# A cross-attention and expert feed-forward block: the attention stage rewritten, and gelu reading PSUM in pieces with its bias

### What is the reference?

```python
# attention, for each batch
s = (c @ w_c + b_c)[:, :, None] + (q @ w_q + b_q)[:, None, :] + einsum('bcd,bqd,d->bcq', c, q, w_cq) + b_cq
a = softmax(s, axis=2)
c2q_att = einsum('bcq,bqd->bcd', a, q)
b_att = softmax(max(s, axis=2), axis=1)
q2c_att = einsum('bc,bcd->bd', b_att, c)[:, None, :]
x = x + concat([c, c2q_att, c * c2q_att, c * q2c_att]) @ W_l.T + b_l
# feed-forward: 8 experts, expert e has tokens 8e to 8e+7 of each batch, F = 512
h = gelu(layernorm(x) @ W1[e] + b1[e])
x = x + h @ W2[e] + b2[e]
```

### What was edited?

The inputs become one tensor, with each transfer's block contiguous in it, and qT comes in four transfers (two before). A group's tokens are arranged so that one transpose of `a` (128x128) serves two tiles, and attention's second matmul takes 64 rows and 64 columns at a time. `cT` and its products stay in token order; the linear layer reads an expert's tokens from them with a step of eight elements. The maxima over a batch are taken from a transpose of `m`, made diagonal, and subtracted by matmuls that accumulate on the masked maxima in PSUM; the sum over the rows gives q2c transposed at once. b_l enters by a matmul of one row. ScalarE runs a one-column Exp and a one-column Gelu ahead of the real ones. VectorE's and PE's orders change, and warm-ups are 38 of 64 columns. In the feed-forward `add_b1` is gone: gelu reads PSUM in four pieces, with b1 as its bias, and the second layer waits piece by piece.

```diff
 # loads
+            for g in range(NG):
+                load_qT(g)
 # ScalarE
+            def enter(function):
+                nc.scalar.activation(scrap[:], ones[:, 0:1], function)._wait_ge(ones_ready, 1)
             def exp_rows(n):
+                nc.scalar.activation(bw[:, half(n), :].rearrange("p t h -> p (t h)"), Q_m,
+                                     ACT.Exp)._wait_ge(msub_done, n + 1).then_inc(bw_ready, 1)
             def copy_a(g):
-                nc.scalar.activation(aT[:, toks(g)], psA[:, 0:GT], ACT.Copy)._wait_ge(at_done, g + 1).then_inc(at_copied[g], 1)
+                nc.scalar.activation(aT[:, g, :], psA[:, 0:P], ACT.Copy)._wait_ge(at_done, g + 1).then_inc(at_copied, 1)
             def gelu(e):
-                nc.scalar.activation(h[:, e, :, :], hb[:, e, :, :], ACT.Gelu_apprx_tanh)._wait_ge(hb_ready, e + 1).then_inc(h_ready, 1)
+                for f in range(FC):
+                    b1 = B_B1 + e * FC + f
+                    piece = nc.scalar.activation(h[:, e, f, :], psH[e % 3][:, f * P:(f + 1) * P], ACT.Gelu_apprx_tanh,
+                                                 bias=later[:, b1:b1 + 1])
+                    if f == 0:
+                        piece._wait_ge(ffn1_done, e + 1)
+                    piece.then_inc(h_ready, 1)
+            enter(ACT.Exp)
             scale_q(0)
...
+            enter(ACT.Gelu_apprx_tanh)
             copy_c2q(2)
 # VectorE
             mean_var(0)
+            add_eps(0)
             moments(1)
-            add_eps(0)
-            moments(2)
             mean_var(1)
-            mean_var(2)
             add_eps(1)
             normalise(0)
-            moments(3)
+            moments(2)
+            mean_var(2)
             add_eps(2)
             normalise(1)
...
-            def add_b1(e):
+            def batch_max(n):
+                nc.vector.reduce_max(nbmax[:, n, :], psM[n][0:HT, 0:P].rearrange("t (h k) -> t h k", h=2), AX_X,
+                                     negate=True)._wait_ge(mt_done, n + 1).then_inc(nbmax_done, 1)
 # TensorE
             def warm_up(n):
-                    nc.tensor.matmul(psW, ones[:], ones[:], start=True, stop=True)
+                    nc.tensor.matmul(psW, ones[:], ones[:, 0:T], start=True, stop=True)
+            def sub_max(n):
+                for b in range(2):
+                    last = nc.tensor.matmul(Q_m[b * T:(b + 1) * T], ones[0:HT, 0:T], spread[:, n, b, :, :].rearrange("k t h -> k (t h)"),
+                                            start=False, stop=True, skip_group_check=True)
...
             def sum_rows(n):
+                nc.tensor.matmul(Q_den, ones[:], bw[:, half(n), :].rearrange("p t h -> p (t h)"), start=True,
+                                 stop=True)._wait_ge(bw_ready, n + 1)
                 for t in range(HT):
+                    last = nc.tensor.matmul(Q_rows[:, 2 * t:2 * t + 2], c[:, n * HT + t, :], bw[:, n * HT + t, :], start=True, stop=True)
             def attend(g):
+                for b in range(2):
+                    for t in range(TILES):
+                        k = slice(t * T, (t + 1) * T)
+                        last = nc.tensor.matmul(psC2[t][:, b * T:(b + 1) * T], q[k, g, b, :],
+                                                aT[k, g, b * T:(b + 1) * T], start=True, stop=True)
+            def bias_l(p):
+                nc.tensor.matmul(psZ[p][:, 0:2 * D].rearrange("p (e d) -> p e d", e=2), ones[0:1, :],
+                                 later[0:1, B_BL:B_BL + D].unsqueeze(1).to_broadcast([1, 2, D]),
+                                 start=True, stop=False, skip_group_check=True)
             def lin(p, n, feature):
                 for i in range(2):
-                    last = nc.tensor.matmul(psZ[p][:, i * D:(i + 1) * D], feature[:, 2 * p + i, :],
+                    last = nc.tensor.matmul(psZ[p][:, i * D:(i + 1) * D], expert(feature, 2 * p + i),
             def ffn2(e):
-                pe.wait_ge(h_ready, e + 1)
                 for f in range(FC):
+                    last._wait_ge(h_ready, FC * e + f + 1)
 # TensorE, order
-            warm_up(18)
+            warm_up(20)
             transpose_c(0)
             warm_up(4)
             score_columns(0)
+            warm_up(4)
+            scores(0)
             score_columns(1)
             transpose_c(1)
             warm_up(4)
-            scores(0)
-            warm_up(2)
             scores(1)
-            warm_up(2)
             transpose_c(2)
             score_columns(2)
+            warm_up(4)
+            transpose_a(0)
+            transpose_m(0)
+            mask_rows(0)
+            warm_up(2)
+            scores(2)
             transpose_c(3)
...
             ffn1(1)
+            transpose_x2n(3)
+            ffn2(0)
             ffn1(2)
+            transpose_x2n(4)
+            ffn2(1)
             ffn1(3)
-            ffn2(0)
-            ffn2(1)
-            transpose_x2n(3)
             ffn2(2)
-            transpose_x2n(4)
             ffn1(4)
+            ffn2(3)
             ffn1(5)
+            ffn2(4)
             ffn1(6)
+            ffn2(5)
             ffn1(7)
-            ffn2(3)
-            ffn2(4)
-            ffn2(5)
             ffn2(6)
             ffn2(7)
```

More of the change, by code:

```diff
@@ L35, with offsets @@
 B_WL, B_BL, B_B1, B_COLS = 0, 4 * D, 5 * D, 5 * D + E * FC
+def offsets(NT):
+    sizes = (("x", P * NT * D), ("qT", D * NT * P), ("first", P * A_COLS), ("later", P * B_COLS), ("q", P * NT * D),
+             ("xe", P * E * D), ("b2", E * D), ("w", E * P * 2 * FC * P))
+    at, end = {}, 0
+    for name, size in sizes:
+        at[name] = end
+        end += size
+    at["end"] = end
+    return at
 def build(nc, NT):
@@ L40, in build, with piece @@
     HT = NT // 2
-    LAST = NG - 1
     assert NT * P == E * P and NG == 4
[L43 to L50, removed]
+    at = offsets(NT)
+    all_d = nc.dram_tensor("all", [at["end"]], F32, kind="ExternalInput").ap()
     out_d = nc.dram_tensor("out", [P, E, D], F32, kind="ExternalOutput").ap()
+    def piece(name, n, cols):
+        start = at[name] + n * P * cols
+        return all_d[start:start + P * cols].rearrange("(p k) -> p k", k=cols)
     with ExitStack() as es:
@@ L99, in build @@
         bsum = sb("bsum", [P, 1])
-        own = sb("own", [P, 2])
         nmax = sb("nmax", [P, NT])
@@ L135, in build @@
         stored = sem("stored")
[L136 to L148, removed]
@@ new lines, in build @@
+        ct_done, ct_copied, s_done, nmax_ready, exp_done = sem("ct_done"), sem("ct_copied"), sem("s_done"), sem("nmax_ready"), sem("exp_done")
+        qc_ready = [sem(f"qc_ready{n}") for n in range(NG)]
+        invden_done, a_ready, at_done, at_copied = sem("invden_done"), sem("a_ready"), sem("at_done"), sem("at_copied")
+        c2q_done, c2q_copied, c_c2q_ready = sem("c2q_done"), sem("c2q_copied"), sem("c_c2q_ready")
+        m_ready, mt_done, nbmax_done, spread_ready = sem("m_ready"), sem("mt_done"), sem("nbmax_done"), sem("spread_ready")
@@ L174, in part_of, with expert, batches, q2c_of @@
             return e if e < 2 else e // 2 + 1
[L176 to L186, removed]
+        def expert(feature, e):
+            return feature[:].rearrange("p (r e) -> p r e", e=E)[:, :, e]
+        def batches(feature, b0, b1):
+            return feature[:, b0 * T:b1 * T].rearrange("p (b k) -> p b k", k=T)
+        def q2c_of(b0, b1):
+            return q2c[:].rearrange("p t h -> p (t h)")[:, b0:b1].unsqueeze(2).to_broadcast([D, b1 - b0, T])
         block = es.enter_context(nc.Block())
@@ L191, in _, with load_qT @@
         def _(sp):
-            def load_x(g):
-                sp.dma_start(x[:, tiles(g), :], x_d[:, tiles(g), :]).then_inc(x_in[g], 16)
             def load_w(e):
[L196 to L208, removed]
+                sp.dma_start(w[:, e, :, :].rearrange("p l f -> p (l f)"), piece("w", e, 2 * FC * P)).then_inc(w_in[e], 16)
+            def load_qT(g):
+                sp.dma_start(qT[:, toks(g)], piece("qT", g, GT)).then_inc(qT_in[g], 16)
+            for g in range(NG):
+                sp.dma_start(x[:, tiles(g), :].rearrange("p t d -> p (t d)"), piece("x", g, TILES * D)).then_inc(x_in[g], 16)
+            sp.dma_start(first[:], piece("first", 0, A_COLS)).then_inc(first_in, 16)
+            for g in range(NG):
+                load_qT(g)
+            sp.dma_start(later[:], piece("later", 0, B_COLS)).then_inc(later_in, 16)
+            sp.dma_start(q[:].rearrange("p g h d -> p (g h d)"), piece("q", 0, NT * D)).then_inc(q_in, 16)
+            sp.dma_start(xe[:].rearrange("p e d -> p (e d)"), piece("xe", 0, E * D)).then_inc(xe_in, 16)
             load_w(0)
             load_w(1)
-            sp.dma_start(b2[:].rearrange("p e d -> p (e d)"), b2_d.to_broadcast([P, E * D])).then_inc(b2_in, 16)
+            sp.dma_start(b2[:].rearrange("p e d -> p (e d)"),
+                         all_d[at["b2"]:at["b2"] + E * D].unsqueeze(0).to_broadcast([P, E * D])).then_inc(b2_in, 16)
             for e in range(2, E):
@@ L252, in scale_q @@
```

(170 more changed lines are left out.)

339 lines of the change are left out of this document (142 added, 197 removed).

### What does the profiler show before the change?

One profiled execution on the slowest core, in us unless ns is written; L12 is line 12 of the kernel. 1 busy time (PEld: TensorE's weight loads), 2 busy tenths in 40 slices (PEclk: granted clock), 3 DMA queues, 4 the chain that ended last, 5 costly groups with the idle time before them and its releaser, 6 DMA issues.

```text
span 48.5 us, 1200 instructions; the slowest of 8 cores (47.9 to 48.5 us)
## 1 busy us (share of the span) xinstructions
PE 44.4 (92%) x376; PEld 40.7 (84%) x376; DVE 29.5 (61%) x116; ACT 17.8 (37%) x48; POOL 17.2 (36%) x32
## 2 busy tenths in 40 slices
PE   0899999899999999999999999999999999999910
PEld 0899998878779689896888999869999999999900
DVE  0014069950782776669991899899988257834220
ACT  0000004943539749357300001239985307650000
POOL 2300019687032130399075147769394000000000
PEclk9999999999999999999999999999999999999999
DMA  0192798889989999999989600000000300003221
GB/s 0 43 167 75 221 273 107 183 305 320 311 260 294 291 375 423 416 385 358 274 274 331 230 30 0 0 0 0 0 0 0 108 14 0 0 0 108 97 65 54
DMA packets 3460, 7.75 MB, mean 160 GB/s; under 512 B 512, under 2 KB 1664, under 8 KB 3456
## 3 DMA queue, kind: packets, MB, share of 16 engines
q1 hardware_dynamic: 3456, 7.69, 52.9%
HBM read 7.16 MB, written 0.52 MB: 159 GB/s over the span
## 4 chain that ended last, share of the span: by engine, by line
PE 92%; issue 2%; DVE 1%; POOL 0%; DVEq 0%; POOLq 0%
PE bank L618 24%; PE bank L702 16%; PE bank L764 16%; PE bank L776 15%; PE bank L696 4%; PE bank L647 3%; PE bank L627 3%; PE bank L637 3%; PE bank L659 2%; PE bank L748 2%; PE bank L682 2%; PE bank L669 2%; PE bank L675 1%; DVE y L517 1%; POOL ones L226 0%
## 5 line engine op out<-in xcount | busy, mean ns | idle before, releaser
L618 PE MATMUL bank<-ones 128*128 128x128 f32 x70 | 12.2, 337 | 1.4 <-POOL ones L226 1.4
L618 PEld LDWEIGHTS bank<-ones 128*128 128x128 f32 x70 | 11.2, 247 | 1.6 <-issue 1.4
L764 PE MATMUL bank<-x2nT,w_sb 128*128 128x128 f32 x64 | 7.8, 277 | 0.0
L764 PEld LDWEIGHTS bank<-x2nT,w_sb 128*128 128x128 f32 x64 | 7.4, 192 | 0.4 <-issue 0.2
L776 PE MATMUL bank<-w_sb,h 128*128 128x128 f32 x64 | 7.6, 275 | 0.0
L776 PEld LDWEIGHTS bank<-w_sb,h 128*128 128x128 f32 x64 | 7.4, 192 | 0.0
L511 DVE TENSOR_TENSOR hb<-bank,later_sb 128x512 f32<-128x512 f32 x8 | 5.4, 683 | 1.4 <-PE bank L764 1.4
L336 ACT ACTIVATE h<-hb 128x512 f32<-128x512 f32 x8 | 4.9, 628 | 2.4 <-DVE hb L511 2.4
L394 DVE BATCH_NORM_STATS2 stat<-x_sb 128x6 f32<-128x128 f32 x8 | 1.9, 284 | 5.7 <-DMA x_sb<-x 5.7
L332 ACT ACTIVATE x2nT<-bank 128x256 f32<-128x256 f32 (+1 forms) x5 | 1.7, 341 | 9.2 <-PE bank L748 9.2
L235 POOL TENSOR_TENSOR rstd<-veps,mhalf 128x2 f32<-128x2 f32 x4 | 2.9, 726 | 6.0 <-DVE veps L407 5.9
(11 more groups left out here) (65 smaller groups left out, 68.2 us busy)
## 6 DMA issues: line engine op xcount, KB each, us to landing
w_sb<-w SPq DMA_DIRECT2D x8, 512.0 KB, 15.3
x_sb<-x SPq DMA_DIRECT2D x4, 128.0 KB, 4.8
qT_sb<-qT SPq DMA_DIRECT2D x2, 256.0 KB, 5.2
q_sb<-q SPq DMA_DIRECT2D x1, 512.0 KB, 8.0
xe_sb<-xe SPq DMA_DIRECT2D x1, 512.0 KB, 9.2
b_sb<-b SPq DMA_DIRECT2D x1, 512.0 KB, 13.7
out<-y SPq DMA_DIRECT2D x3, 128.0 KB, 1.7
later_sb<-later SPq DMA_DIRECT2D x1, 336.0 KB, 7.1
```

The costliest lines, as they stand in the source:

```text
L618: nc.tensor.matmul(psW, ones[:], ones[:], start=True, stop=True)
L764: last = nc.tensor.matmul(psH[e % 3][:, f * P:(f + 1) * P], w[:, e, 0, f * P:(f + 1) * P], x2nT[:, e, :], start=True, stop=True)
```

### How long did it take before?

| what | us |
|---|---|
| time before, median of 3 (lowest to highest) | 50.17 (49.72 to 50.27) |
| the profiled execution: its time | 50.02 |
| its span on the slowest core (all cores 47.9 to 48.5) | 48.5 |
| PE busy | 44.4 (92%) |
| PE weight loads busy | 40.7 (84%) |
| VectorE (DVE) busy | 29.5 (61%) |
| ScalarE (ACT) busy | 17.8 (37%) |
| GpSimd (POOL) busy | 17.2 (36%) |

### Did it help?

Change in run time: +59.8%.

The kernel takes 80.05 us (median of 4, 80.01 to 80.05) against 50.22 us before (49.72 to 50.39): a ratio of 1.598, 95% interval 1.592 to 1.605. In the profiled execution all eight cores have spans of 78.3 to 78.5 us, where they had 47.9 to 48.5.

The account below looks back on a forecast made before the run. It took TensorE's own work from the first transpose, at 8.71 us, and how early that transpose may start as the bound. Start -0.6, TensorE work -1.0 and feed-forward +0.4 gave -1.2 us: 49.0 us, range 47.8 to 50.3.

Parts of the forecast that it names:

- The warm-ups' price: TensorE behind the first transpose: 17 warm-ups (4.2 us) become 18 at half the columns (about 2.2 us), -2.0 us.
- The attention stage's sum: TensorE's work in the rewritten stage, warm-ups included: savings of -2.0 and -1.6, additions of 0.7 and 1.9, net -1.0 us.
- small matmuls: Attention stage on TensorE: the added mask, subtract and sum matmuls cost 0.7 us.
- four bias rows: Linear layer's bias on TensorE: four rows of 256 columns add 1.9 us.
- what went: TensorE before the feed-forward: row-maximum spreading, half of the weight transposes and the q2c transposes go, -1.6 us.
- The linear layer's step of eight elements: Linear layer's 64 weight loads: if strided ones took twice 0.12 us, the sum ends near 53 us; given little chance.
- The start: Before TensorE's first transpose: epsilon is added at once, so the normalise releasing TensorE comes earlier, -0.6 us.
- The feed-forward: TensorE already packed there, so dropping the bias add (5.4 us of Vector) gains nothing directly; alternation adds 0.3 to 0.5 us.
- The predicted wait: Feed-forward: the transpose following the second expert's first layer waits for a normalise, +0.3 to 0.5 us.

### Why was the prediction wrong?

I forecast 49.0 us, within 47.8 to 50.3, by a sum of durations taken with TensorE at its full rate; it measured 80.05.

**The main cause: TensorE ran at half rate, 1.2 instead of 2.4 GHz, for most of the kernel.** The step that failed is the price of the half-width warm-ups, -2.0 us: the forecast took a warm-up of 64 columns as half the cost of one of 128 and asked nothing else of it. But in the old kernel the warm-ups are what TensorE does while its clock comes up: they take 421 ns an instruction until near 7 us and 275 from there on. With 64 columns they kept a median of 421 ns to the end. In the new kernel the transposes up to 25 us take 421 ns or more each, and only behind the start of the linear layer 272. Two single edits show it. The old kernel with 64-column warm-ups and nothing else changed took 59.42 us in place of 49.72. The new kernel with 128-column ones took 70.97 in place of 80.05.

The trace of the old kernel held the sign, and the forecast passed over it: the warm-ups had a mean of 337 ns, where the linear layer's and the feed-forward's matmuls of the same shape had 275 to 280, while the granted clock read 1.00 throughout.

The rewritten stage also loses the clock by itself, once it has it: with 128-column warm-ups the granted clock was 1.00 up to 20 us and 0.50 from 22 to 40, behind waits of 0.73 and 0.43 us, transposes and matmuls of 64 and 8 columns. With the sum's matmuls widened and 13 warm-ups added, four cores of eight kept it to 29 us or later; with a contiguous operand in the linear layer as well (a version that leaves out the picking of each expert's tokens), all eight did, and one core kept it throughout and took 58.4 us. With the contiguous operand and 64-column warm-ups, cores took 74.4 us or more. By this difference the clock is about 16 of the 30 us, and rather more, since the 58.4 hold 13 added warm-ups; several edits lie between the two, so this is an estimate and no single edit's result.

The Trainium skill says in "TensorE: Matmul & The Clock Gate", Part 1, that the throttled state is the default, and activity lifts it; the traces agree, with 421 ns a warm-up instruction at the start of both kernels. In the attention stage one core kept the clock with all the transposes in place; no run here separated them from short matmuls and waits, so which of them lost the clock there stays open.

**The warm-ups' price (forecast -2.0 us).** Nil at half rate. A 64-column warm-up instruction took 0.214 us there, a 128-column one 0.215. The sums over the rows, with the same 128 weight columns and only two moving ones, took 0.214 too (eight from 32.63 to 34.34 us), while a score instruction with 64 weight columns and 64 moving ones took 0.061 (eight from 14.66 to 15.15). So the load of 128 weight columns sets the time. The score group that the price was taken from had 64 weight columns too, and that was overlooked. The Trainium skill states it in "TensorE: Matmul & The Clock Gate", "LDWEIGHTS (loading the stationary operand)": a load costs by its columns. The trace agrees in direction: at half rate the score group's loads of 64 columns took 216 ns and the warm-ups' of 128 took 333. At full rate 64 and 128 moving columns were not compared on a load of 128.

**The attention stage's sum (forecast -1.0 us, with +0.7 for small matmuls).** Mis-sized by the same error: a matmul with two moving columns still loads 128. The core that kept the clock prices it at full rate: from its first transpose to the second part of the linear layer it took 25.2 us, against 15.6 in the old kernel. Counting each group to the start of the next, these 9.6 us are:

| part of the stage | forecast | on the core of 58.4 us |
|---|---|---|
| warm-ups, without the 13 added | -2.0 | +0.3 |
| the 13 added warm-ups (0.26 us each) | none | +3.4 |
| mask (0.9), subtraction (0.4), sums over the rows (2.4, widened there, against 0.7) | +0.7 | +3.0 |
| four bias rows | +1.9 | +2.5 |
| what went (maxima spread over the rows, transposes of weights and q2c), less the new transposes of the maxima | -1.6 | -1.5 |
| a wait for ScalarE's copy of c2qT | 0 | +1.05 |
| the rest, mostly the linear layer's first part | 0 | +0.7 |

Without the added warm-ups about 6 us are left, an estimate, as some of them fill time in which TensorE would wait. The sign of the sum was wrong, even at full rate.

**The linear layer's step of eight elements (named as the strongest way to slower).** The mechanism was right and the chance given to it too small: 338 ns a load against 192 with the clock at 1.00, and 0.24 us an instruction against 0.112, twice as forecast for that case. The forecast's own price for it, 53 us, was wrong: 0.12 us more in each of 64 instructions is 7.7 us, which makes 56.7. What it cost here was less, 3.0 to 4.0 us (contiguous alone: 74.4 to 75.4 us a core, against 78.4), because most of the layer ran at half rate, where a contiguous load takes 0.213 us an instruction anyway. By these figures it would cost about 8 us with the clock up throughout (an estimate: 64 times 0.128). The Trainium skill, "Advanced Engine Details and Errata", "SBUF Cachelines", says that accesses which each go to another 16-byte line pay a penalty; a step of 32 bytes is such a case, and the trace agrees.

**The start (forecast -0.6 us).** It came out at +1.26. VectorE had `c` ready at 5.88 us, 2.6 us sooner than 8.44, more than forecast, since the first epsilon add no longer waited and the second pair of x tiles landed sooner (x took 2.8 us from issue to landing, 4.8 before). But 20 warm-ups of 0.43 us stood ahead, and TensorE came to it at 9.97 us instead of 8.71. With 128-column warm-ups it came at 8.80 us on the slowest core, and at 8.08 on the core of 58.4 us: the warm-ups, and not VectorE, set the start in the new kernel.

**The feed-forward (forecast +0.3 to 0.5 us, and no gain by the freed VectorE).** The second half was right: VectorE's 5.4 us of bias adds went, and the stage took 15.7 us against 15.6. The first half was too high: +0.1. The wait that it was for did not come in this kernel: the transpose behind the second expert's first layer waited for nothing, and the next one, behind the third's, 0.30 us. The predicted wait came where the linear layer in front was fast: 0.91 us on the core of 58.4 us, with 0.37 at the next transpose, and 16.9 us for the stage (39.16 to 56.07).

The account of the 30.4 us on a core (48.0 to 78.4): 3 to 4 the strided loads, about 16 the clock, and 10.4 what the core of 58.4 us still takes above the old kernel's 48.0, with about 3.4 of added warm-ups in it. The parts overlap, and only the first is one edit's difference.

### What carries over to other kernels?

A filler matmul is there for what it makes the engine do, and has to be priced by the clock it keeps and not by its columns: before making one narrower, ask what the stretch behind it would take at half rate, and look for matmuls of one shape with two lengths in one trace. Price a small matmul by its weight load, from a row with the same number of weight columns; where that load is the longer part, cutting its moving columns saved nothing here, and in the warm-ups it cost the clock. A layout step moved from a copy (here off the critical path) into TensorE's weight operand is paid on the bounding engine: here 3 to 4 us.

### What did the runs show of the hardware?

The granted clock can read 1.00 where the engine is at half rate: in the new kernel's stretch from 10 to 48.5 us the profile gives 1.00, and its transposes take 421 ns as the warm-ups do that open every kernel here, against 272 later. In the runs where the clock first rose and then fell, the column reads 0.50 over the same lengths. The length of a known shape is the surer sign. The stretch in the profile after, with the granted clock third from the end:

```profile
10.00:48.50 38.50, 36.82 (x191) 29.43 (x190) 7.88 (x31) 8.43 (x33) 1.24 (x2) 1.00 0.47 144
```

A strided weight load takes nearly the same at either rate (medians of 336 to 338 ns), so it hides the turn of the clock, which a contiguous one (333 and 192 ns) shows. And in the run with 13 added warm-ups and the contiguous operand, eight cores with one program and one shape of data lost the clock for different spells in one execution (means of 1.000 to 0.919), with 5.2 us between the fastest and the slowest of them.
